# The second product of the first mixture as three single-pass 32-bit products

**Profiler page.** The page is one execution under the profiler, slowest core; times in us unless marked ns, Lnnn a source line. Parts: engine busy times, 40 slices in busy tenths (PEclk is TensorE's granted clock), DMA queues, the critical chain, the costliest instruction groups (busy, mean ns, idle before and its releaser), DMA issues. The chain is left out here.

```text
span 1778.9 us, 44433 instructions
## 1 busy us (share of the span) xinstructions
PE 1512.6 (85%) x17326; PEld 1287.1 (72%) x17326; DVE 926.1 (52%) x2126; ACT 726.8 (41%) x1698; POOL 525.9 (30%) x771
## 2 busy tenths in 40 slices
PE   6999764899997899966799969998769978888894
PEld 5888653589995678755699958997557775666794
DVE  5665557631115888737622256676465443466423
ACT  3555456524441555524133316665222232445122
POOL 3444144222212434323155413221110210433251
PEclk9999885999998999987899979999889888898897
DMA  4212002178873221012499852331100466311594
GB/s 147 55 50 51 7 8 44 54 284 330 328 278 108 56 51 50 21 32 57 157 381 353 296 208 80 94 94 50 48 4 17 153 221 214 87 39 38 210 365 172
DMA packets 107001, 235.37 MB, mean 132 GB/s; under 512 B 36584, under 2 KB 56552, under 8 KB 99664
## 3 DMA queue, kind: packets, MB, share of 16 engines
q1 hardware_dynamic: 95040, 207.41, 35.3%
q0 software_dynamic: 8016, 21.90, 3.3%
q10 hardware_dynamic: 3776, 3.67, 0.6%
HBM read 213.07 MB, written 19.79 MB: 131 GB/s over the span
## 5 line engine op out<-in xcount | busy, mean ns | idle before, releaser
L2508 ACT ACTIVATE g<-ps,b 128x128 f32<-128x128 f32 x340 | 124.8, 368 | 223.8 <-PE ps L2448 199.6
L2448 PEld LDWEIGHTS ps<-xt,w 128*128 128x128 f32 x1728 | 205.6, 192 | 9.8 <-DMA w<-in_L_ffn_w 3.2
L2448 PE MATMUL ps<-xt,w 128*128 128x128 f32 x1728 | 207.4, 275 | 4.2 <-DMA w<-in_L_ffn_w 2.1
L2459 PE MATMUL ps<-w,g 128*128 128x256 f32 x864 | 201.0, 380 | 0.8 <-DMA w<-in_L_ffn_w 0.6
L2459 PEld LDWEIGHTS ps<-w,g 128*128 128x128 f32 x864 | 157.5, 190 | 19.4 <-DMA w<-in_L_ffn_w 1.5
L2549 POOL DMA_INDIRECT results<-y,dest x85 | 83.9, 987 | 220.2 <-DVE y L2680 219.9
L2544 POOL DMA_INDIRECT x<-rows,token x82 | 80.0, 975 | 176.8 <-DVEq L2651 152.7
L2577 DVE COPY xt<-ps 128x256 f32<-128x256 f32 x85 | 36.1, 424 | 169.9 <-PE ps L2433 166.3
L2680 DVE COPY y<-ps 128x256 f32<-128x256 f32 x85 | 36.0, 424 | 157.9 <-PE ps L2459 153.4
L797 PE MATMUL ps<-c,w 128*128 128x258 f32 x512 | 94.6, 297 | 7.0 <-DVE pt L1108 5.8
L937 ACT ACTIVATE p<-sc,nmax 128x257 f32<-128x257 f32 x128 | 58.1, 503 | 81.3 <-DVE nmax L1065 81.3
(11 more groups left out here) (505 smaller groups left out, 3449.5 us busy)
## 6 DMA issues: line engine op xcount, KB each, us to landing
w<-in_L_ffn_w SPq DMA_DIRECT2D x124, 512.0 KB, 6.1
w<-in_L_ffn_w SPq DMA_DIRECT2D x46, 1024.0 KB, 4.9
c<-in_ctx SPq DMA_DIRECT2D x96, 258.0 KB, 2.9
w<-in_L_ffn_w SPq DMA_DIRECT2D x44, 256.0 KB, 3.7
rows<-in_w_L_xattn SPq DMA_DIRECT2D x32, 192.0 KB, 2.5
rows<-in_w_L_xattn SPq DMA_DIRECT2D x8, 768.0 KB
values<-v SPq DMA_DIRECT2D x8, 544.0 KB, 3.0
vx<-values SPq DMA_DIRECT2D x32, 136.0 KB, 3.4
```

The costliest lines, as they stand in the source:

```text
L2448: mm = nc.tensor.matmul(hidden_bank(par, h), b.w1[:, at, c, h * P:(h + 1) * P], b.xt[:, par, c, :], start=c == 0, stop=c == DC - 1)
L2459: mm = nc.tensor.matmul(k.ps[:, YB + par, 0:D], b.g[:, par, h, :], b.w2[:, at, h, :], start=h == 0, stop=h == HC - 1)
L2508: nc.scalar.activation(b.g[:, par, h, :], hidden_bank(par, h), func, bias=b.b1[:, at, h:h + 1]).then_inc(s.g_ready, 1)
```

**Timings so far.**

| | before |
|---|---|
| runs, us | 1767.51, 1760.91, 1773.04 |
| median, us | 1767.51 |
| span of the profiled execution, us | 1778.9 |
| TensorE matmul busy, us (share of the span) | 1512.6 (85%) |
| VectorE busy | 926.1 (52%) |
| ScalarE busy | 726.8 (41%) |
| GpSimd busy | 525.9 (30%) |
| L2459, second product, all three mixtures, busy us | 201.0 (864 records) |
| L2448, first product, all three mixtures, busy us | 207.4 (1728 records) |

**Computes.**

```python
logits = xf @ gate_w + gate_b
top_w, top_idx = jax.lax.top_k(logits, K)            # K = 2
top_w = jax.nn.softmax(top_w, axis=1).astype(x.dtype)
comb = jnp.zeros((n, E), x.dtype).at[jnp.arange(n)[:, None], top_idx].add(top_w)
h = jax.nn.gelu(jnp.einsum('nd,edh->enh', xf, w1) + b1[:, None, :], approximate=False)
y = jnp.einsum('enh,ehd->end', h, w2) + b2[:, None, :]
out = jnp.einsum('ne,end->nd', comb, y)              # n = 1024, d = 256, h = 1024, E = 8
```

**Change tried.** For the mixture with the hidden width above 512, the second matrix and the gelu values are each written as a rounded part (type `float32r`, which a matmul reads in one pass) and the rest. ScalarE rounds a block's second matrix, GpSimd and VectorE subtract to get one half of its rest each, and VectorE rounds the gelu values and takes their rest, two chunks at a time. The second product is then three `float32r` matmuls per chunk: rounded times rounded, rounded times rest, rest times rounded. The second matrix's place in the ring is loaded again once its rest is made. ScalarE's order is the gelus of block n, then the rounding of the matrix of block n + 1. The diff also deletes the functions `gate` and its table, which nothing calls.

```diff
@@ -2324,10 +2203,14 @@
     down = k.down8 if E == 8 else k.down16
     XB, HB, YB, IB = 0, 2, 6, 7
     RING = 4 if hid <= 512 else 2
+    IN_TERMS = hid > 512
+    HI, LO = 0, 1
+    TERMS = ((HI, HI), (HI, LO), (LO, HI))
     names = ("logits_done rounded step exp_done mask_ready ranks_done z_kept first_ready hot_ready rows_done idx_ready experts_ready "
              "w1_loaded0 w1_loaded1 w1_loaded2 w1_loaded3 b1_loaded0 b1_loaded1 b1_loaded2 b1_loaded3 w2_loaded0 w2_loaded1 w2_loaded2 w2_loaded3 x_loaded0 x_loaded1 x_loaded2 x_loaded3 comb_ready comb_turned comb_spread bias_done "
-             "sent0 sent1 xt_done xt_ready h_done g_ready y_done y_ready summed noted squared rooted inverted scaled finished " + " ".join(f"back{t}" for t in range(NT)))
+             "sent0 sent1 xt_done xt_ready h_done g_ready y_done y_ready summed noted squared rooted inverted scaled finished " + " ".join(f"back{t}" for t in range(NT)) + " w2_hi w2_low_pool w2_low_dve g_hi g_split")
     with stage(k, names) as (block, s), \
+            (buffers(k, F32R, w2=[P, 2, 2, HC, D], g=[P, 2, 2, HC, P]) if IN_TERMS else nullcontext(None)) as t_, \
             buffers(k, l=[P, NT, E], r=[P, NT, E], eq=[P, NT, E], pick=[P, top, NT, E], pr=[P, NT, E],
                     own=[P, top, NT, E], m=[P, NT], m1=[P, NT], sm=[P, NT], rs=[P, NT], total=[P, E], over=[P, E, NT],
                     count=[P, E], end=[P, E], slot=[P, NT, E], valid=[P, NT, E], held=[P, top, NT], lost=[P, top, NT],
@@ -2367,7 +2250,11 @@
             def body(n, at):
                 sp.wait_ge(s.g_ready, (n + 1) * HC)
                 e = load_w1(n + RING, at)
-                sp.wait_ge(s.y_done, n + 1)
+                if IN_TERMS:
+                    sp.wait_ge(s.w2_low_pool, n + 1)
+                    sp.wait_ge(s.w2_low_dve, n + 1)
+                else:
+                    sp.wait_ge(s.y_done, n + 1)
                 load_w2(e, at)
 
             sp.dma_start(k.rows.rearrange("(t p) d -> p t d", p=P), k.z[:]).then_inc(s.z_kept, 16)
@@ -2449,7 +2336,24 @@
                                               start=c == 0, stop=c == DC - 1)
                     mm.then_inc(s.h_done, 1)
 
+            def outputs_in_terms(n, slot, first):
+                par = slot % 2
+                pe.wait_ge(s.w2_low_pool, n + 1)
+                pe.wait_ge(s.w2_low_dve, n + 1)
+                if not first:
+                    pe.wait_ge(s.y_ready, n - 1)
+                for h in range(HC):
+                    if h % 2 == 0:
+                        pe.wait_ge(s.g_split, n * (HC // 2) + h // 2 + 1)
+                    for i, (p1, p2) in enumerate(TERMS):
+                        mm = nc.tensor.matmul(k.ps[:, YB + par, 0:D], t_.g[:, p1, par, h, :], t_.w2[:, p2, par, h, :],
+                                              start=h == 0 and i == 0, stop=h == HC - 1 and i == 2)
+                mm.then_inc(s.y_done, 1)
+
             def outputs(n, slot, rounds, first):
+                if IN_TERMS:
+                    outputs_in_terms(n, slot, first)
+                    return
                 par, (at, turns) = slot % 2, place_of(slot, rounds)
                 pe.wait_ge(w2_loaded[at], 16 * (turns + 1))
                 if not first:
@@ -2516,11 +2420,30 @@
             nc.scalar.activation(f.pr[:], f.l[:] if kind == "capacity" else f.pr[:], ACT.Exp,
                                  scale=-1.0 if kind == "capacity" else 1.0).then_inc(s.exp_done, 1)
             nc.scalar.activation(f.warm[:], k.ones[:, 0:1], func)
-            with act.Fori(0, NB // RING) as it:
-                for at in range(RING):
-                    body(RING * it + at, at, it)
-            for n in range(NB // RING * RING, NB):
-                body(n, n % RING, n // RING)
+            def round_second(n, at, turns, par, first=False):
+                act.wait_ge(w2_loaded[at], 16 * (turns + 1))
+                if not first:
+                    act.wait_ge(s.y_done, n - 1)
+                nc.scalar.copy(t_.w2[:, HI, par], b.w2[:, at]).then_inc(s.w2_hi, 1)
+
+            if IN_TERMS:
+                body(0, 0, 0)
+                round_second(0, 0, 0, 0, first=True)
+                round_second(1, 1, 0, 1, first=True)
+                body(1, 1, 0)
+                round_second(2, 0, 1, 0)
+                with act.Fori(1, (NB - 1) // 2) as it:
+                    body(2 * it, 0, it)
+                    round_second(2 * it + 1, 1, it, 1)
+                    body(2 * it + 1, 1, it)
+                    round_second(2 * it + 2, 0, it + 1, 0)
+                body(NB - 1, 0, (NB - 1) // 2)
+            else:
+                with act.Fori(0, NB // RING) as it:
+                    for at in range(RING):
+                        body(RING * it + at, at, it)
+                for n in range(NB // RING * RING, NB):
+                    body(n, n % RING, n // RING)
             nc.scalar.activation(k.warm[:], k.eps[:, 0:1], ACT.Sqrt)
             act.wait_ge(sent[0], 16 * ((NB + 1) // 2))
             act.wait_ge(sent[1], 16 * (NB // 2))
@@ -2551,12 +2474,21 @@
 
             pool.wait_ge(s.z_kept, 16)
             pool.wait_ge(s.idx_ready, 1)
+            def second_rest(n):
+                pool.wait_ge(s.w2_hi, n + 1)
+                nc.gpsimd.tensor_tensor(t_.w2[:, LO, n % 2, 0:HC // 2], b.w2[:, n % RING, 0:HC // 2], t_.w2[:, HI, n % 2, 0:HC // 2],
+                                        ALU.subtract).then_inc(s.w2_low_pool, 1)
+
             for n in range(1, 5):
                 gather(n)
+            if IN_TERMS:
+                second_rest(0)
             for n in range(NB):
                 if n > 0 and n + 4 < NB:
                     pool.wait_ge(s.xt_done, n + 1)
                     gather(n + 4)
+                if IN_TERMS and n + 1 < NB:
+                    second_rest(n + 1)
                 scatter(n)
 
         @block.vector
@@ -2671,9 +2603,29 @@
             step(nc.vector.tensor_tensor(f.own[:], f.pick[:], spread(f.comb[:], top, 1), ALU.mult))
             step(nc.vector.tensor_reduce(f.share[:], f.own[:], AX.X, ALU.add))
 
+            def split_values(n, par):
+                for q in range(HC // 2):
+                    pair = slice(2 * q, 2 * q + 2)
+                    dve.wait_ge(s.g_ready, n * HC + 2 * q + 2)
+                    nc.vector.tensor_copy(t_.g[:, HI, par, pair], b.g[:, par, pair]).then_inc(s.g_hi, 1)
+                    dve.wait_ge(s.g_hi, n * (HC // 2) + q + 1)
+                    nc.vector.tensor_tensor(t_.g[:, LO, par, pair], b.g[:, par, pair], t_.g[:, HI, par, pair],
+                                            ALU.subtract).then_inc(s.g_split, 1)
+
+            def second_rest(n, par):
+                dve.wait_ge(s.w2_hi, n + 1)
+                nc.vector.tensor_tensor(t_.w2[:, LO, par, HC // 2:HC], b.w2[:, par, HC // 2:HC], t_.w2[:, HI, par, HC // 2:HC],
+                                        ALU.subtract).then_inc(s.w2_low_dve, 1)
+
             def body(n, par, turns, first=False, last=False):
+                if IN_TERMS:
+                    split_values(n, par)
+                if IN_TERMS and first and par == 0:
+                    second_rest(0, 0)
                 if not last:
                     take_turned(n + 1, 1 - par)
+                if IN_TERMS and not last:
+                    second_rest(n + 1, 1 - par)
                 if not first:
                     dve.wait_ge(sent[par], 16 * turns)
                 dve.wait_ge(s.y_done, n + 1)
```

More of the change, by code:

```diff
@@ L1942, in _ @@
             wide(1)
[L1945 to L2059, removed]
@@ L2063 @@
-EXP_AT = {"softmax": 3, "masked": 3, "capacity": 2}
 def ffn(k, w, n_exp, hid, w1, w2, func, comb, comb_t, into, b1=None, row_bias=None, also=None, raw=None):
```

**Estimate beforehand.** TensorE was taken to set the pace in the first mixture, with DMA not far behind. Gain 14 us, minus 4.5 for the start, minus 4 for tighter loads: about 6 us faster, 1762 us, range 1748 to 1779.

**Outcome.** New time over old: 1.0084, so slower.

The kernel became slower: 1783.93 us, median of 11 runs (1777.73 to 1788.6), against 1766.17 us for the kernel before in the same series (1760.91 to 1776.52). The ratio is 1.0084 with a 95% interval of 1.0062 to 1.0106, so 11 to 19 us were lost; the two medians lie 17.8 us apart. The predicted time was 1762 us and its range ended at 1779.

What follows compares the result with a forecast made beforehand.

Steps and rivals of the forecast that it cites:

- the second product gets 0.62 us shorter: Second product of each first-mixture block: three passes take 2.83 us in place of 3.45, 14 us over 23 blocks.
- the start costs 4.5 us once: Ahead of block 0: rounding (1.9 us) and half the rest (about 2.6 us) stand in line before the first second product.
- tighter loads: First-mixture blocks: DMA share near 0.95 and the second matrix needed almost one product earlier; some 4 us taken off.
- a late matrix as the way to be wrong: First-mixture blocks: late second matrix, gelus queue, 8 us per block, about 1789 us; slower by over 1% had chance 0.16.
- The added work has room beside TensorE: First mixture: ScalarE's rounding takes 1.9 us, half the rest about 2.6 us on GpSimd, fitting beside TensorE.
- 118 ns for one matmul of the three passes: Second product: matmul distance about 118 ns, taken from the dense layer's three passes; 24 take 2.83 us.

**Why the prediction was wrong.**

The prediction said: the second product gets 0.62 us shorter in each of 23 blocks, the start costs 4.5 us once, tighter loads take back 4 us, and the sum is 6 us faster. The time rose instead (ratio 1.0084), and two terms of that sum failed. Read from the traces of the kernel before, the changed one, and one with only the order of the two loads turned, the same sum is 11.8 us gained in 22 blocks, 18.6 us lost to late loads and 9.7 us lost at the start, together 16.5 us lost.

**The main cause is the order of the two loads.** In the kernel before, a block's second matrix was needed only for the second product and was asked for when the second product two blocks earlier was done. In the changed kernel it must land about one product earlier, because ScalarE has to round it, but SyncE still asked for it 1.03 us behind the first matrix, which is needed slightly later, and so 1.9 us after the gelus of a block. It landed 7.3 us after its issue (median), and ScalarE waited 41 us for it over the mixture. Turning only the order of the two loads, with every byte and every instruction kept, brought the request forward to 0.5 us before the end of the gelus, the landing to 5.1 us behind the request, ScalarE's wait to 4.2 us and a block from 7.55 to 6.70 us. Over 22 blocks that is 18.6 us, and the whole kernel went from 1783.9 us to 1765.1, level with the kernel before (ratio 0.9995, interval 0.9977 to 1.0012). Whether the earlier request or the shorter landing would have been enough by itself was not tried. The step that failed is the term of 4 us for tighter loads: it was taken from the bandwidth that was left, and the place and moment of the request decided. The prediction had named a late matrix as the way to be wrong, with 8 us a block, but by another wait: there the gelus queue behind the late rounding. In the changed kernel TensorE waited 14.0 us for VectorE's split of the gelu values ahead of second products, and 0.7 us for gelus ahead of first ones; only with GpSimd's subtraction cut to 8 columns did the wait for gelus grow to 7.6 us. The Trainium skill, "DMA: Bandwidth & Descriptors", section "Two DMAs through the same engine are not ordered", states that within one queue of one DMA engine descriptors start in order but are pipelined. The landing times agree as far as they go: the matrix issued second took 7.3 us, and issued first 5.1 us.

**The start cost 9.7 us, not 4.5.** The prediction added one rounding (1.9 us) and half a subtraction (2.6 us). The trace shows the second product of block 0 starting 11.8 us behind the first (3.8 before), since behind the rounding and GpSimd's four gathers, GpSimd's subtraction, the end of the split of the values and VectorE's half of the rest came one after the other. That is 8.1 us. The other 1.7 us come with the clock: behind 7.9 us with 0.01 us of work TensorE was granted 0.52, and the 24 matmuls took 5.1 us, against 2.95 at the full clock and 3.45 for the 16 records they replace. Moving three operations of block 0 ahead, on top of the turned loads, took 3.9 us off the start and made the kernel faster than before: ratio 0.9957 (0.9937 to 0.9977).

**"The added work has room beside TensorE" was half right.** By busy time there was room: VectorE was busy 14.73 of 20 us. But VectorE and GpSimd got in each other's way, which busy times don't tell. VectorE's rounding of 128x256 took 0.28 us by itself and 2.14 us while GpSimd subtracted, ending 0.16 us after it. GpSimd's subtraction took 2.4 us by itself and 3.41 us when VectorE's own 1.23 us subtraction had begun first. The trace before already held such a case: the dense layer's subtraction of 5.28 us, from which the prediction took its price, began at 1320.45 while a subtraction of VectorE ran until 1321.29. The Trainium skill, "SBUF — State Buffer", section "SBUF: two separate sides", calls the ports that these two share an exclusive lock, which whoever starts first holds for the whole instruction; both of these cases agree with that. A third is less clear: at the start a cast that by the profile began at 373.08, 0.46 us ahead of GpSimd's subtraction, was held up all the same and took 2.97 us. The blocking did harm above all together with the late loads: with GpSimd's subtraction cut to 8 columns and the loads still late a block took 7.19 us in place of 7.55, but with the loads in order and the subtraction whole it took 6.70, and with the subtraction cut and the loads cut to an eighth 6.65. A late matrix pushes the subtraction onto the cast that TensorE waits for next; with the matrix in time, the same cast is still blocked (1.44 us), while TensorE is still busy with the first product.

**The gain itself was right in kind and a little too large.** The prediction took 118 ns for one matmul of the three passes; in the new product 24 took 2.95 us, 123 ns each, and the second product shrank by 0.50 us instead of 0.62. Where nothing was in the way (subtraction and loads both cut) a block took 6.65 us against 7.24, 0.59 less; the other 0.09 us lie mostly in the step from the transposes to the second product (0.14 us in place of 0.22).

What stays open: whether asking earlier or landing sooner mattered more in the turned loads; how far the start, still 6.1 us longer than before with its three operations moved ahead, can be shortened; and why a cast that began ahead of GpSimd's subtraction was held up.

**What to carry to other kernels.**

When a change puts a new reader between a load and its old reader, look for the load's place in the queue and the moment of its request, and not only at the bandwidth: what is needed first is to be asked for first. When work is handed to VectorE and GpSimd because both have idle time, look at when their instructions fall beside each other; the harm comes if the blocked one is the next that TensorE waits for. A pipeline with more stages pays all of them in a row at its first block, so write that chain out by hand, engine by engine, before calling it a fixed cost.

**What the hardware showed beyond that.**

An instruction's width says little beside a busy neighbour: GpSimd's subtraction of 8 columns took 1.24 us where VectorE's subtraction of 1.23 us had begun 0.05 us earlier (0.22 us at the start, where no subtraction of VectorE was under way when it began), and VectorE's 128x64 product took 2.23 us instead of 0.23 beside GpSimd's. Copies of VectorE that read PSUM were not held up: one of 0.42 us ran at 424.74 in the middle of GpSimd's 3.41 us, and the 46 of the mixture took 417 ns on average. In the run with the early start TensorE had 0.27 us of work in the 4.3 us ahead of the first second product, and the granted clock was 0.50, the level of 1.2 GHz, from that product's start to 380 us.
